# Cross-attention scores: bf16 parts stacked through DRAM, or fp32 K kept on chip with block-diagonal queries

**Profiler page.** How to read it: one execution, slowest core, us unless ns; L and a number is a source line. 1 busy time by engine, 2 the same in 40 slices (tenths; PEclk the granted TensorE clock), 3 DMA queues, 4 the chain that set the end, 5 groups by cost and what they waited for, 6 DMA issues and landing times.

```text
span 1115.8 us, 26952 instructions
## 1 busy us (share of the span) xinstructions
PE 930.6 (83%) x10592; PEld 717.2 (64%) x10592; DVE 606.4 (54%) x1410; ACT 464.2 (42%) x678; POOL 285.9 (26%) x232
## 2 busy tenths in 40 slices
PE   6988657689999999999998988867677977985898
PEld 5777543366666666666666777745566866975588
DVE  3444545456666666666666355555555445324625
ACT  3466542255555555555555545423212021221132
POOL 3123302223333333333332010023204334330000
PEclk9999885699999999999999899977668989976899
DMA  8000027557777777777776060000000000000000
GB/s 281 2 0 0 1 77 147 114 126 153 152 151 151 151 153 159 155 155 156 155 155 125 2 226 0 1 20 0 0 1 1 1 0 0 0 2 19 1 1 17
DMA packets 71587, 84.02 MB, mean 75 GB/s; under 512 B 4588, under 2 KB 65012, under 8 KB 71540
## 3 DMA queue, kind: packets, MB, share of 16 engines
q1 hardware_dynamic: 71542, 83.39, 32.9%
HBM read 64.46 MB, written 18.91 MB: 75 GB/s over the span
## 4 chain that ended last, share of the span: by engine, by line
PE 31%; issue 23%; DMA 17%; POOL 10%; DVE 7%; ACT 7%; SPq 3%; POOLq 0%; ACTq 0%; DVEq 0%
PE ps L223 30%; DMA k_parts<-arena 9%; DMA arena<-k_parts 7%; SPq L357 2%; POOL arena L1229 2%; ACT arena L898 2%; PE ps L411 2%; POOL rstd L277 1%; POOL arena L296 1%; POOL arena L292 1%; POOL arena L293 1%; ACT QS L916 1%; POOL sm L1208 1%; POOL arena L1235 1%; DVE arena L1314 1%
## 5 line engine op out<-in xcount | busy, mean ns | idle before, releaser
L223 PE MATMUL ps<-arena 125*32 125x112 f32 (+8 forms) x6832 | 416.9, 270 | 34.8 <-ACT arena L898 12.2
L223 PEld LDWEIGHTS ps<-arena 125*32 125x32 f32 (+4 forms) x6832 | 325.7, 140 | 133.8 <-issue 100.7
L1321 DVE TENSOR_REDUCE arena<-ps 112x1 f32<-112x500 f32 x384 | 252.7, 677 | 144.8 <-PE ps L223 143.9
L1004 ACT ACTIVATE arena<-ps 125x896 f32<-125x896 f32 x192 | 176.2, 918 | 163.8 <-PE ps L223 162.8
L898 ACT ACTIVATE arena<-ps 128x1024 f32<-128x1024 f32 (+7 forms) x121 | 88.5, 745 | 262.3 <-PE ps L223 135.8
L223 PE MATMUL ps<-arena,QS 96*112 96x500 bf16 x384 | 159.3, 425 | 17.9 <-DMA arena<-k_parts 11.4
L223 PEld LDWEIGHTS ps<-QS,arena 97*125 97x125 bf16 x1536 | 122.5, 141 | 19.8 <-issue 6.9
L223 PE MATMUL ps<-QS,arena 97*125 (+1 forms) x1536 | 127.3, 226 | 1.1 <-ACT QS L898 1.1
L292 POOL TENSOR_TENSOR arena<-arena 128x500 f32<-128x500 f32 x45 | 51.1, 1136 | 296.7 <-ACT arena L991 296.7
L411 PE MATMUL ps<-CT,arena 128*128 128x128 f32 x352 | 60.2, 320 | 51.0 <-DVE arena L1496 11.8
L223 PEld LDWEIGHTS ps<-arena,QS 96*112 (+1 forms) x384 | 50.8, 134 | 71.5 <-issue 36.9
(11 more groups left out here) (145 smaller groups left out, 841.3 us busy)
## 6 DMA issues: line engine op xcount, KB each, us to landing
k_parts<-arena SPq DMA_DIRECT2D x48, 375.0 KB, 3.4
arena<-k_parts SPq DMA_DIRECT2D x48, 375.0 KB, 5.1
arena<-in_ctx_t SPq DMA_DIRECT2D x16, 750.0 KB, 6.9
arena<-k_parts SPq DMA_DIRECT2D x48, 250.0 KB, 5.7
arena<-k_parts SPq DMA_DIRECT2D x48, 125.0 KB, 5.8
arena<-in_l_w SPq DMA_DIRECT2D x1, 2048.0 KB, 12.7
FW<-in_f_w SPq DMA_DIRECT2D x1, 1024.0 KB, 7.5
arena<-in_a_wq SPq DMA_DIRECT2D x1, 512.0 KB, 4.3
```

Of the source, the lines that this page charges most:

```text
L223: return nc.tensor.matmul(o, lhsT, rhs, start=start, stop=stop, **kw)
L1004: nc.scalar.activation(PX[kt % 2][0:KN].rearrange("p (a h) q -> p a (h q)", a=2), ps[0:KN, 2 * (kt % 2):2 * (kt % 2) + 2, 0:4 * XQ], ACT.E ...
L1321: nc.vector.tensor_reduce(MX[0:XQ, q % XG, q // XG:q // XG + 1], ps[0:XQ, 5 + q % 2, 0:KC], AX.X, ALU.max)\
```

**Timings so far.**

| what | value |
|---|---|
| timed runs | 1107.61, 1113.84, 1115.4 us (median 1113.84) |
| span of the profiled execution | 1115.8 us |
| TensorE matmul busy over the span | 930.6 us (83%) |
| VectorE, ScalarE, GpSimd busy | 606.4, 464.2, 285.9 us |
| DMA moved | 84.02 MB |
| from 330 to 430 us: PE, DVE, ACT, POOL busy | 92.91, 70.41, 56.86, 36.55 us of 100 |
| granted TensorE clock there | 1.00 |

**Computes.**

```python
x = x + attn0(layernorm(x))
# second sub-layer, for x [16, 56, 128] and ctx [16, 1500, 128]
q = heads(layernorm(x) @ W_q.T + b_q)      # [16, 16 heads, 56, 8]
k = heads(ctx @ W_k.T + b_k)               # [16, 16 heads, 1500, 8]
v = heads(ctx @ W_v.T + b_v)
p = softmax(q @ k.T / sqrt(8))             # exact maximum over the 1500 rows
x = x + merge(p @ v) @ W_o.T + b_o
x = x + ffn0(layernorm(x)); x = x + attn1(layernorm(x))
x = x + xattn1(layernorm(x), ctx); x = x + ffn1(layernorm(x))
```

**Modification.** K stays on chip in float32 (one copy of each third by ScalarE), with the 16 heads' widths on 128 partitions: even heads on rows 0 to 63, odd heads on rows 64 to 127. The queries are one float32 block-diagonal tile: in each half of the rows, 8 heads by 56 tokens are 448 columns. A slot's scores become two float32 matmuls of 64 rows and 448 columns, one on each half of the rows, and each gets its shift from a bf16 matmul of a 64-row tile of ones. The maximum's pass keeps its 24 matmuls per batch, now float32 over 64 rows, in alternating halves, two in every slot, three slots further ahead. The split, the trips through DRAM and the copies that stack the queries are gone; ScalarE copies V where VectorE did; the loop over batches is unrolled on TensorE. The weights of the queries and of V are laid out on chip by more and smaller loads.

```diff
+        def first_items(kt):
+
+            at = 2 * (kt + AHEAD)
+            return [(1 + (at + k) // (THIRDS * XG), (at + k) % (THIRDS * XG)) for k in (0, 1)]
...
+                pe.wait_ge(cross_cleared, 4)
                 for u in (0, 1):
                     pe.wait_ge(attn_xnT2, 2 * i + u + 1)
-                    for n in range(XG):
-                        ins = mm(bank(u, 2, 2)[0:STACK, n * TILE:(n + 1) * TILE], WQS[:, n, :], XNT[:, u, :])
-                    ins.then_inc(attn_stack, 1)
+                    mm(bank(u, 2)[:, 0:TILE], WQP, XNT[:, u, :]).then_inc(attn_stack, 1)
...
             def first_scores(b, u, q):
 
-                n, h = q // XG, q % XG
-                if h == 0:
-                    pe.wait_ge(ins_[n], 16 * len(K_RUNS) * (b + 1))
+                n, g = q // XG, q % XG
+                lo, at = 64 * (g % 2), g // 2 * XQ
+                if g == 0:
+                    pe.wait_ge(cross_k, THIRDS * b + n + 1)
                 if not (isinstance(b, int) and b == 0 and q < 2):
                     pe.wait_ge(cross_top, THIRDS * XG * b + q - 1)
-                mm(ps[0:XQ, 5 + q % 2, 0:KC], QS[0:STACK, b, h, :], KS[u][0:STACK, h, n * KC:(n + 1) * KC])\
+                mm(ps[0:XQ, 5 + q % 2, 0:KC], QB[lo:lo + 64, b, at:at + XQ], KT_[u][lo:lo + 64, n * KC:(n + 1) * KC])\
                     .then_inc(cross_smax, 1)
 
             def shift_row(b):
 
                 pe.wait_ge(cross_negated, b + 1)
-                for h in range(XG):
-                    ins = mm(ps[SHIFT:SHIFT + 1, 5 + h // 4, (h % 4) * XQ:(h % 4 + 1) * XQ],
-                             CB[0:XQ, h:h + 1], identb[0:XQ, 0:XQ])
+                for g in range(XG):
+                    lo, at = 64 * (g % 2), g // 2 * XQ
+                    ins = mm(ps[lo:lo + 64, 7, at:at + XQ], CB[0:XQ, g:g + 1].broadcast_to([XQ, 64]), identb[0:XQ, 0:XQ])
                 ins.then_inc(cross_shift, 1)
 
-            def scores(b, u, kt):
-
-                if kt == 0:
-                    pe.wait_ge(cross_shifted, b + 1)
-                for h in range(XG):
-                    ins = mm(ps[0:KN, 2 * (kt % 2) + h // 4, (h % 4) * XQ:(h % 4 + 1) * XQ],
-                             KS[u][0:SHIFT + 1, h, kt * KN:(kt + 1) * KN], QS[0:SHIFT + 1, b, h, :])
-                ins.then_inc(cross_scores, 1)
+            def products(b, u, kt, t):
+                lo = 64 * t
+                mm(ps[0:KN, 2 * (kt % 2) + t, 0:XH], KT_[u][lo:lo + 64, kt * KN:(kt + 1) * KN], QB[lo:lo + 64, b, :], stop=False)
+
+            def shifted(u, kt, t):
+                lo = 64 * t
+                return mm(ps[0:KN, 2 * (kt % 2) + t, 0:XH], onesb[lo:lo + 64, :], SH[lo:lo + 64, u, :], start=False)
 
...
             def cross(turn, u, next_too=True, second_too=True):
 
                 b = 2 * turn + u
-                q = 0
                 for kt in range(KT):
-                    if kt > 0:
-                        scores(b, u, kt)
-                    if next_too and FIRST[kt]:
-                        first_scores(b + 1, 1 - u, q)
-                        q += 1
-                    if next_too and kt % 4 == 1:
-
-                        pe.wait_ge(cross_kf, THIRDS * (b + 2) + (kt // 4 if second_too else 0))
-                        project_v(b + 1, 1 - u, kt // 4)
+                    items = [(b + ahead, (u + ahead) % 2, q) for ahead, q in first_items(kt)
+                             if (next_too if ahead == 1 else second_too)]
+                    following = (b, u, kt + 1) if kt < KT - 1 else (b + 1, 1 - u, 0) if next_too else None
+                    if following:
+                        if following[2] == 0:
+                            pe.wait_ge(cross_shifted, b + 2)
+                        for t in (0, 1):
+                            products(*following, t)
+                        for t in (0, 1):
+                            ins = shifted(following[1], following[2], t)
+                        ins.then_inc(cross_scores, 1)
+                    outputs(b, u, kt)
+                    for item in items:
+                        first_scores(*item)
+                    if next_too:
+                        if kt in (1, 5, 8):
+                            n = (1, 5, 8).index(kt)
+                            if second_too or n == 0:
+                                pe.wait_ge(cross_k, THIRDS * (b + 2) + n)
+                            else:
+                                pe.wait_ge(cross_v, THIRDS * (b + 1) + n)
+                            project_v(1 - u, n)
+                        elif kt == 9:
+                            pe.wait_ge(cross_v, THIRDS * (b + 2))
+                            shift_row(b + 1)
                     if second_too and kt % 4 == 3:
-                        pe.wait_ge(cross_v, THIRDS * (b + 1) + kt // 4 + 1)
+                        if kt < KT - 1:
+                            pe.wait_ge(cross_v, THIRDS * (b + 1) + kt // 4 + 1)
+                        else:
+                            pe.wait_ge(cross_shifted, b + 2)
                         project_k(turn + 1, u, kt // 4)
...
+            pe.wait_ge(cross_k, 2 * THIRDS)
             shift_row(0)
-            pe.wait_ge(load_ones, 32)
-            scores(0, 0, 0)
-            with pe.Fori(0, PAIRS - 1) as p:
+            for q in range(2 * AHEAD):
+                first_scores(1, 1, q)
+            pe.wait_ge(cross_shifted, 1)
+            for t in (0, 1):
+                products(0, 0, 0, t)
+                ins = shifted(0, 0, t)
+            ins.then_inc(cross_scores, 1)
+            for p in range(PAIRS - 1):
                 cross(p, 0)
                 cross(p, 1)
...
             def take_k(b, u, n):
 
                 act.wait_ge(cross_k_proj, THIRDS * b + n + 1)
-                bias = PC[:, P_BK:P_BK + 1]
-                if not (isinstance(b, int) and b == 0):
-                    act.wait_ge((cross_out0, cross_out1, cross_out2)[n], 16 * b)
-                nc.scalar.activation(kp[:, n, 0, :], ps[:, 7, 0:KC], ACT.Identity, bias=bias)
-                nc.scalar.activation(kf[:, n, :], ps[:, 7, 0:KC], ACT.Identity, bias=bias).then_inc(cross_kf, 1)
-
-            def take_shift(b):
+                nc.scalar.activation(KT_[u][:, n * KC:(n + 1) * KC], ps[:, 7, 0:KC], ACT.Identity, bias=PC[:, P_BK:P_BK + 1])\
+                    .then_inc(cross_k, 1)
+
+            def take_v(b, u, n):
+                act.wait_ge(cross_v_proj, THIRDS * b + n + 1)
+                copy(VX[u][0:KN, 4 * n:4 * n + 4, 0:XG * VW].rearrange("p k (h w) -> p k h w", w=XD + 1)[:, :, :, 0:XD],
...
                     dve.wait_ge(attn_stack, 2 * i + u + 1)
-                    nc.vector.tensor_tensor(qf[0:STACK, u],
-                                            bank(u, 2, 2)[0:STACK, :].rearrange("p (g n) -> p g n", n=TILE),
-                                            wide(PC[0:STACK, P_BQ:P_BQ + XG], TILE), ALU.add).then_inc(attn_qf, 1)
+                    for b in (0, 1):
+                        ins = nc.vector.scalar_tensor_tensor(
+                            QB[:, 4 * i + 2 * u + b, :].rearrange("p (h q) -> p h q", q=S),
+                            over(bank(u, 2)[:, HALF * b:HALF * b + S], XG), BQ[:, 0:1],
+                            wide(BLK[:, :], S), ALU.add, ALU.mult)
+                    ins.then_inc(attn_qf, 1)
```

More of the change, by code:

```diff
@@ L17 @@
 XQ = 2 * S
+XH = XG * S
 K_PART = (0, 1, 2, 0, 1, 0)
 Q_PART = (0, 0, 0, 1, 1, 2)
-K_RUNS = (3, 2, 1)
 STACK = len(K_PART) * 2 * XD
-SHIFT = STACK
 KT, KN = 12, 125
@@ L36 @@
 GROK = 30.0
-FIRST = (2, 3, 2, 3, 2, 3, 2, 3, 2, 2, 0, 0)
-assert sum(FIRST) == THIRDS * XG
+AHEAD = 3
 C_IDENT, C_COS, C_SIN, C_CAUSAL, C_TRI, C_ONES = 0, 128, 256, 384, 448, 576
@@ L90, in decoder_kernel @@
         XNT = sb("XNT", [128, 2, TILE])
-        QS = sb("QS", [SHIFT + 1, B, XG, XQ], bf16)
+        QB = sb("QB", [128, B, XH])
+        SH = sb("SH", [128, 2, XH], bf16)
         PO = sb("PO", [128, PAIRS, 2, 2, TILE])
@@ L96, in decoder_kernel @@
         FW2 = sb("FW2", [128, E * F0 // 128, D])
-        ones = sb("ones", [125, XG * SK // 125], bf16)
+        onesb = sb("onesb", [128, KN], bf16)
+        BLK = sb("BLK", [128, XG])
+        BQ, BV = sb("BQ", [128, 1]), sb("BV", [128, 1])
         mask8 = sb("mask8", [128, PAIRS], mybir.dt.uint8)
@@ L120, in decoder_kernel @@
         WQ, WK, WV, WO = take(INNER), take(INNER), take(2, 8 * DH), take(8, D)
-        WQS = take(XG, STACK)
+        WQS, WQP = take(XG, 2 * XD), take(D)
         work = place[0]
@@ L125, in decoder_kernel @@
         XFT = take(2, TILE)
-        q_work = place[0]
         XF = take(2, D)
[L128 to L135, removed]
+        CX = [take(SK) for _ in range(2)]
+        KT_ = [take(SK) for _ in range(2)]
         PX = [take(XG, XQ) for _ in range(2)]
         MX, CM, CB = take(XG, THIRDS), take(XG), take(XG, dt=bf16)
[L138 to L142, removed]
         VX = [take(KT, VROW) for _ in range(2)]
@@ L177, in decoder_kernel @@
```

(183 more changed lines are left out.)

36 lines of the change are left out of this document (9 added, 27 removed).

**Estimate beforehand.** The prediction took TensorE to set the pace in the cross-attention. Slots cost 100 us more, the self-attention (36 us) and the start of the cross-attention (14 us) give back 50: about 50 us slower, 1162 us, range 1125 to 1215.

**Effect.** The edit cost 13.8% of the run time.

The kernel after takes 1265.16 us (median of 4 runs, 1264.54 to 1268.26) against 1111.53 us before: 1.138 times the time before, 95% interval 1.133 to 1.144. The span of the profiled execution went from 1115.8 to 1262.4 us, 146.6 us more.

A forecast was written before the change was run, and what follows sets the result against it.

The forecast's parts named there:

- the slot: Cross-attention: a slot goes from 2.29 to 2.85 us, costing 95 us over 14 full batches and some 5 us after.
- the gain at the start of the cross-attention: First batches of the cross-attention: their slow start, which waits for DRAM, gives back perhaps 14 us.
- the gain in the self-attention: Query copies (4.47 us) and nearly all of the stacked projection (5.42 us) go: about 9 us in each of four iterations, 36 us.
- TensorE sets the pace of the slots: Cross-attention before the change: TensorE sets the pace, at 27.5 us a batch and 2.29 us a slot.
- halves of 64 rows run side by side: New score matmuls: 64-row halves can overlap; 32 float32 matmuls of 56 columns took 1.15 us, against 3.0 us in a row.
- halves in a row: Cross-attention slots: if the 64-row halves don't overlap, a slot takes 4.4 us and the kernel above 1400 us; no separate chance.
- a float32 matmul holds TensorE several times as long as a bf16 one: Score passes: a float32 matmul of 500 columns holds TensorE 0.84 us, a bf16 one is over within 0.30 us.

**Why the prediction was wrong.**

The main cause of the outcome is that the score passes became float32, which fills TensorE: with K and the queries in bf16 (their low parts left out), and the order, the waits and the number of matmuls as in the change, the kernel took 1054.0 us where the change takes 1265.2 us. A batch of the cross-attention takes 37.6 us after, 25.0 us in that bf16 version (from the shift of one batch at 210.20 us to that of the fourteenth after it at 560.29 us), and 27.8 us before. Over 14 batches the change thus costs (37.6 - 27.8) x 14 = 137 us of the 146.6 us that the span grew.

The direction was right and the size was not: about 50 us slower was forecast, about 150 us came. Three terms of the sum failed: the slot was too small by 43 us with its ends, the gain at the start of the cross-attention was a loss, 34 us off, and the gain in the self-attention was too large by 20 us. Point by point:

- **Right: TensorE sets the pace of the slots, and halves of 64 rows run side by side.** In the slots after, TensorE is busy 583.48 of 584 us. That alone would not show it, since it is also busy 98 of 100 us in the bf16 version; the fall from 37.6 to 25.0 us a batch does. A pair of float32 matmuls of 500 columns takes 1.80 us at a granted clock of 0.50; with both on the same 64 rows it took 3.46 us at that clock. The forecast of over 1400 us for halves in a row, as the other way to be wrong, did not come about.
- **Right: a float32 matmul holds TensorE several times as long as a bf16 one** (0.84 us against at most 0.30 us for 500 columns in the forecast). The pair took 0.25 us in bf16 and 0.93 us in float32, the two products 0.19 and 0.75 us. The Trainium skill's page "FP8 and Floating Point Precision", section "Matmul Precision", says that true float32 goes through the array in four passes; the trace agrees with 0.75 to 0.19 us.
- **Too small: the slot, 2.85 us forecast, 3.1 us measured, 42 us over 14 batches.** The sum took each part by itself, as its columns need it. In place a pair is 0.93 us, and 1.03 us when a K or V projection follows (forecast 0.84); a projection of K 1.03 us (forecast 0.84, read where the matmul behind it used 96 rows); the products behind it 0.86 in place of 0.75 us. The outputs, at 0.52 us, are below the 0.59 us forecast. A part of the surplus is the price of going from matmuls over 64 rows to matmuls over all rows and back. With the projections moved ahead of the outputs, so that a pair always runs into the products, the pair and the products lost their 0.10 and 0.11 us, a slot with a projection of K fell from 3.72 to 3.52 us, one with V from 3.76 to 3.55 us, and the span by 16.6 us, for the same work. The 0.09 us of every pair and the 0.19 us of the projection did not go away, so it stays open what they are; other borders of this kind are likely, but not shown. The Trainium skill's page "TensorEngine Tiling (Array Packing)", section "Key Properties", says that a change of the tiling mode drains TensorE. The trace agrees in so far as such borders cost time here; that a drain is what costs it, no run shows.
- **Wrong: 36 us given back in the self-attention; 16 us were.** The copies that stack the queries (4.47 us) and the projection of the stacked queries (5.42 us in the last iteration, at a reduced clock; 3.73 us in the others) were counted in full, four times over. After, the times from one projection of these queries to the next are shorter by 2.8, 4.4 and 5.0 us (30.1, 29.9 and 28.4 us against 32.9, 34.4 and 33.4 us), and the time from the last of them to the first projection of K by 3.4 us. TensorE's next scores now wait 2.21 us for VectorE's block-diagonal queries, so most of the 3.73 us projection came back as a wait. Which work took the place of the copies on the chain was not tried. A piece on the chain that ended last was here an upper bound of what its removal brought, not its price.
- **Wrong: 14 us given back at the start of the cross-attention; it grew by 20 us.** The forecast counted only the wait for DRAM that goes away, and put the float32 work there at nothing. But ahead of the first slot there is nothing to run beside: 24 float32 matmuls for the first maximum, in a chain with VectorE and ScalarE, at a granted clock of 0.50 throughout, where a pair takes 1.80 us and more. It takes both, float32 and the low clock. With K and the queries in bf16, at the same clock of 0.50, this stretch took 45.6 us; with float32 and TensorE kept busy by added matmuls, the clock rose to 1.00 and it took 48.0 us; with float32 at 0.50 it takes 65.6 us, against 45.5 us before (clock 0.55). So even without the price of float32 the end of the trips through DRAM gave nothing back here (45.6 against 45.5 us). The Trainium skill's page "TensorE: Matmul & The Clock Gate", Part 1, says that the throttled clock is the default and that activity releases it; the run with added matmuls agrees, while in a run with all score matmuls on rows 0 to 63 the clock stayed at 0.50 with TensorE busy for over 1600 us.

Together: slots and their ends 143 us where 100 us were forecast, the start of the cross-attention +20 where -14 was, the self-attention -16 where -36 was: 147 in place of 50 us. The rest of the kernel did not move (472.3 and 471.6 us).

**What to carry to other kernels.**

A roundabout way to a float32 product (parts in bf16, stacked into the rows, even with trips through DRAM) can beat float32 operands on chip where TensorE is the limit, as here: TensorE's 37 us of idle time in 442 us was all that the removal of the trips could give back in the slots, while the float32 matmuls made each batch 10 us longer. When a slot is summed from single durations, take the duration of each matmul beside the neighbours that it will have, and add a border cost (here 0.1 to 0.2 us) wherever the division of the rows changes. Look at the granted clock of every stretch that the change lengthens: the same pair of matmuls took 1.80 us at 0.50 and 0.93 us at 1.00.

**What was not expected of the hardware.**

In a run that put all score matmuls on rows 0 to 63 (which leaves out the odd heads' scores) and changed nothing else, the granted clock stayed at 0.50 from 140 to 1912 us of the span, though TensorE's records fill nearly all of that time (500.00 busy of 500 us between 1000 and 1500 us); the same matmuls spread over both halves ran at 1.00. The kernel took 2415.3 us where the doubled columns alone had let me expect 1530 us. The clock rose to 1.00 only in the last slots, from 1917 us on, just behind a group of eight 128x128 matmuls (1912.88 to 1914.78 us), and there matmuls on rows 0 to 63 alone did run at 1.00. The runs show that this happened, not why.
